# The V eviction of the last 24 tiles moved from ScalarE to VectorE

### Which function is being tuned?

```python
xn = _layernorm(x, axis=-1)                      # x: (2, 8192, 1024)
# attention branch: 16 heads of 64
xn = _rmsnorm(xn, scale1)
qkv = jnp.einsum('bnc,fc->bnf', xn, qkv_w)
phi = lambda t: jnp.exp(-0.5 * t * t)
q, k = (phi(q), phi(k))
kv = jnp.einsum('bhnd,bhne->bhde', k, v)
z = 1.0 / (jnp.einsum('bhnd,bhd->bhn', q, k.sum(2)) + 1e-06)
out = jnp.einsum('bhnd,bhde,bhn->bhne', q, kv, z)
...
# second branch: a gated feed-forward whose inputs and weights
# are rounded to FP4 in blocks of 16 before each product
return x + attention_and_mlp + fp4_ffn
```

### What was edited?

For tiles 40 to 63 the two copies of V from `PC` and `PD` into `vext` are issued on VectorE instead of ScalarE. Their place in the emission order stays the same.

```diff
+        veng = 'scalar' if t < 40 else 'vector'
+        def vcp(e_, dst, src):
+            if hasattr(e_, 'copy'):
+                return e_.copy(dst, src)
+            return e_.tensor_copy(dst, src)
-        oprw(p, 'scalar', lambda sc, vext=vext: sc.copy(
-            vext.ap[:].rearrange("p (h e) -> p h e", e=65)[:, 0:8, 0:64],
+        oprw(p, veng, lambda e_, vext=vext: vcp(
+            e_, vext.ap[:].rearrange("p (h e) -> p h e", e=65)[:, 0:8, 0:64],
             PC.ap[:].rearrange("p (h e) -> p h e", e=64)[:, 0:8, :]),
             reads=[PC], writes=[vext])
-        oprw(p, 'scalar', lambda sc, vext=vext: sc.copy(
-            vext.ap[:].rearrange("p (h e) -> p h e", e=65)[:, 8:16, 0:64],
+        oprw(p, veng, lambda e_, vext=vext: vcp(
+            e_, vext.ap[:].rearrange("p (h e) -> p h e", e=65)[:, 8:16, 0:64],
             PD.ap[:].rearrange("p (h e) -> p h e", e=64)[:, 0:8, :]),
             reads=[PD], writes=[vext])
```

### What does the profiler show before the change?

One profiled execution on the slowest core, in us unless ns is written; L12 is line 12 of the kernel. 1 busy time (PEld: TensorE's weight loads), 2 busy tenths in 40 slices (PEclk: granted clock), 3 DMA queues, 4 the chain that ended last, 5 costly groups with the idle time before them and its releaser, 6 DMA issues.

```text
span 3894.4 us, 28414 instructions; the slowest of 8 cores (3860.8 to 3894.4 us)
## 1 busy us (share of the span) xinstructions
PE 1624.3 (42%) x7488; PEld 713.5 (18%) x7488; DVE 2266.2 (58%) x3865; ACT 763.6 (20%) x1155; POOL 608.2 (16%) x453
## 2 busy tenths in 40 slices
PE   0654555579822112220076565105234334331189
PEld 0322222234411001000022222002111111110033
DVE  2888888873344666663245666531776776777111
ACT  0433333344410001110022222001122112111000
POOL 0222222220000111110012112211122122121000
PEclk9877777789965556655578777557667667665578
DMA  4222122222113111112332111134000000000842
GB/s 162 73 71 67 61 71 73 71 66 65 49 57 78 54 40 49 41 38 89 108 94 77 63 64 66 33 87 96 15 8 15 15 8 15 15 8 15 156 116 87
DMA packets 219655, 237.31 MB, mean 61 GB/s; under 512 B 173028, under 2 KB 173028, under 8 KB 218470
## 3 DMA queue, kind: packets, MB, share of 16 engines
q1 hardware_dynamic: 194502, 151.07, 14.4%
q0 software_dynamic: 13472, 51.92, 4.2%
q10 hardware_dynamic: 11520, 32.51, 2.1%
HBM read 127.46 MB, written 66.58 MB: 50 GB/s over the span
## 4 chain that ended last, share of the span: by engine, by line
DVE 48%; PE 21%; issue 11%; DMA 11%; SPq 3%; POOL 3%; ACT 2%; DVEq 1%; ACTq 0%; POOLq 0%
DVE q_m L376 3%; DVE q_lt L373 3%; DVE q_amax L330 3%; DMA wldB<-conv_wT 3%; DVE q_a L360 2%; DVE q_g L409 2%; DVE q_m L388 2%; DVE q_m L394 2%; DVE q_m L406 2%; DMA wqld<-w_down 2%; DVE q_m L400 2%; DVE q_m L382 2%; PE PA L1000 2%; DVE q_lt L385 2%; DVE q_m L391 2%
## 5 line engine op out<-in xcount | busy, mean ns | idle before, releaser
L355 POOL TENSOR_TENSOR q_ss<-q_sgn,q_hs 128x1024 f32<-128x1024 f32 (+1 forms) x140 | 247.9, 1771 | 1951.2 <-DVE q_hs L346 1109.5
L1000 PE MATMUL PA<-wgT,xqTall 128*128 128x512 bf16 x384 | 113.7, 446 | 733.9 <-ACT hsila L1014 524.5
L373 DVE TENSOR_SCALAR q_lt<-q_a 128x1024 bf16<-128x1024 f32 (+1 forms) x140 | 137.0, 978 | 140.8 <-POOL q_a L360 140.8
L360 DVE TENSOR_TENSOR q_a<-q_a,q_inv 128x1024 f32<-128x1024 f32 (+1 forms) x48 | 92.1, 1918 | 199.5 <-ACT q_a L326 193.4
L575 PE MATMUL PA<-wTs,xTa 128*128 128x512 bf16 x256 | 119.6, 467 | 192.3 <-ACT xTa L570 179.7
L575 PE MATMUL PA<-wTs,xTb 128*128 128x512 bf16 x256 | 120.5, 471 | 168.9 <-ACT xTb L570 151.6
L1000 PEld LDWEIGHTS PA<-wgT,xqTall 128*128 128x128 bf16 x384 | 41.0, 109 | 795.4 <-issue 767.5
L360 POOL TENSOR_TENSOR q_a<-q_a,q_inv 128x1024 f32<-128x1024 f32 x92 | 181.8, 1976 | 0.0
L326 ACT ACTIVATE q_a<-wqld 128x1024 f32<-128x1024 f32 x76 | 71.7, 944 | 463.3 <-DMA wqld<-w_down 224.1
L1078 PE MATMUL PA<-wdT,hqTall 128*128 128x512 bf16 x176 | 79.6, 452 | 168.2 <-DMA hqTall<-hqspill 168.2
L376 DVE TENSOR_SCALAR q_m<-q_a 128x1024 bf16<-128x1024 f32 (+1 forms) x140 | 142.0, 1014 | 0.0
(11 more groups left out here) (242 smaller groups left out, 4569.2 us busy)
## 6 DMA issues: line engine op xcount, KB each, us to landing
xb<-x_all SPq DMA_DIRECT2D x64, 512.0 KB, 4.2
wldB<-conv_wT SPq DMA_DIRECT2D x32, 512.0 KB, 3.6
wld<-qkv_wT SPq DMA_DIRECT2D x8, 1536.0 KB, 6.6
wqld<-w_gate POOLq DMA_DIRECT2D x22, 512.0 KB, 4.5
wqld<-w_up POOLq DMA_DIRECT2D x22, 512.0 KB, 4.4
wqld<-w_down POOLq DMA_DIRECT2D x16, 704.0 KB, 5.2
hqspill<-hq ACTq DMA_DIRECT2D x16, 704.0 KB, 3.1
wgq<-wqout POOLq DMA_DIRECT2D x22, 256.0 KB, 2.5
```

Source lines behind the costliest of these rows:

```text
L355: oprw(p, 'gpsimd', lambda g, NB=NB, W=W, sgn=sgn, hs=hs, ssb=ssb: g.tensor_tensor(ssb.ap[:, 0:W].rearrange("p (a b) -> p a b", b=QB), sgn ...
L360: oprw(p, u_eng, lambda g, NB=NB, W=W, inv=inv, qa=qa: g.tensor_tensor(qa.ap[:, 0:W].rearrange("p (a b) -> p a b", b=QB), qa.ap[:, 0:W].re ...
L373: oprw(p, 'vector', lambda g, W=W, q_a=q_a: g.tensor_scalar(q_lt.ap[:, 0:W], q_a.ap[:, 0:W], 0.25, None, ALU.is_gt), reads=[q_a], writes=[ ...
L1000: oprw(p, 'tensor', lambda T, kc=kc, occ=occ, w=w, pg=pg, t=t: T.matmul(pg.ap[:, 0:w], xqTallC[kc].ap[:, kc * S_core + t * 128:kc * S_core ...
```

### How fast was the old version?

| | |
|---|---|
| time, median of 2 runs | 3955.11 us (3948.21 to 3962.02) |
| the profiled execution's own time | 3895.95 us |
| its span on the slowest core (core 1) | 3894.4 us |
| spans of the 8 cores | 3860.8 to 3894.4 us |
| VectorE busy | 2266.2 us (58%) |
| TensorE matmul busy | 1624.3 us (42%) |
| ScalarE busy | 763.6 us (20%) |
| GpSimd busy | 608.2 us (16%) |
| V evictions on ScalarE (`vexta`, from `PC`) | 32, median 588 ns |
| window 200:400, tiles with weight quantization | VectorE 178.09 of 200 us, TensorE 104.97, clock 0.77 |
| window 880:1080, tiles without it | TensorE 178.87 of 200 us, VectorE 64.69, ScalarE 86.71, clock 1.00 |

### What happened to the run time?

New time over old: 1.0229, so slower.

The changed kernel took 4005.00 us, the median of 11 runs (3968.21 to 4080.62). The kernel before, now over 10 runs, took 3902.72 us (3884.16 to 4003.73). The ratio is 1.0229, with a 95% interval from 1.0185 to 1.0274: slower by 2.3%, which is 89 us of 3902.72. In some executions the cores of one die run at a lower clock, whatever the kernel; the ratio leaves the slowest of these out, while the two medians hold them, which is why the medians lie 102 us apart. The four executions of the changed kernel in which every core was granted 0.706 or more took 3968.21 to 3973.65 us; the three shortest of the kernel before took 3884.16 to 3885.13 us. Of the changed kernel's profiled run (4015.9 us) I read core 5 (clock 0.711), beside core 5 of the kernel before (0.713).

What follows compares the result with a forecast made beforehand. TensorE was taken to set the pace, with VectorE's in-order evictions delaying its xT copies. Waits of 50 + 3, quantization 8.5 and clock falls 27 summed to about 88 us, giving 4042 us, range 4005 to 4068.

Steps and rivals of the forecast that it cites:

- The xT wait: TensorE's wait for the xT copy: 3.3 us more in each of 15 tiles, some 50 us; other tiles add 3 us.
- The weight quantization behind tile 40's copy: VectorE's quantization at tile 40 must wait for V too, moving tile 41's copy by 8 to 9 us.
- The clock: TensorE's idle time grows to about 4.3 us, so its clock falls 15 times at 1.8 us, 27 us.
- The sum of 88 us: Whole slowdown: 50 for xT waits, 3 for other tiles, 8.5 for quantization, 27 for clock, about 88 us.
- The predicted 4042 us: Time of the whole changed kernel, range 4005 to 4068 us; slower by over 2% given 0.63.
- The way to no slowdown beyond 2%: TensorE's clock holds and evictions overlap a little, so the kernel ends near 4012 us; within 2% given 0.36.

### Why was the prediction right in its mechanism and wrong in its level?

The main cause: in the last 24 of the first stage's 64 tiles, the copies of V out of TensorE's accumulators (the evictions) stand on VectorE ahead of the statistics and the normalization of later tiles and of the copy of the next transposed tile to `xT`, the operand that TensorE multiplies next. VectorE runs its instructions in order, so all of it waits for the end of the V products, and TensorE then waits for `xT`. This wait grew from 30.0 to 87.5 us over 24 tiles; slower products behind the longer pauses added 24.2 us, and a longer tail of the stage 9.0 us. It is the place and not the work: with the evictions on VectorE but behind the next xT copy, TensorE waited 30.0 us again and the kernel took 1.0043 of the time before; with the evictions left on ScalarE and on VectorE, in their place, only a copy of one column of the evicted V, it took 1.0277, where the change took 1.0229. The Trainium skill, PSUM — Partial Sum Buffer, section Engine vs sequencer instructions, calls VectorE's queue strictly first in, first out. The trace agrees: VectorE idled 9.33 us in front of an eviction.

Point by point, on core 5 (every fourth tile is the core's own and has a third product, Q, behind V):

- **The xT wait, forecast 3.3 us more in the 15 tiles that follow one without Q, 50 us, and 3 us for the statistics of own tiles and the last two tiles.** Right. The pause behind a tile without Q went from 1.05 to 4.32 us (4.63 where an own tile's statistics are copied too), and behind one with Q it stayed at 1.05 us, since Q's 3.5 us cover it. Without tile 41 the waits grew by 52.1 us.
- **The weight quantization behind tile 40's copy, which with the change must wait for V too, forecast 8 to 9 us.** Too large: TensorE's wait ahead of tile 41 grew from 5.64 to 11.06 us, by 5.4. I had moved the 13.5 us of quantization as they stood. Before, they overlapped GpSimd's products, and two of VectorE's instructions took long; core 5 before:

```profile
863.48 2.42 DVE L385 TENSOR_TENSOR q_lt<-q_lt,q_m 128x1024 bf16<-128x1024 bf16 x1
866.01 2.24 DVE L388 TENSOR_SCALAR q_m<-q_a 128x1024 bf16<-128x1024 f32 x1
```

```profile
863.20 2.16 POOL L355 TENSOR_TENSOR q_ss<-q_sgn,q_hs 128x1024 f32<-128x1024 f32 x1 [15.11 <-DVE q_m L379]
865.33 2.37 POOL L360 TENSOR_TENSOR q_a<-q_a,q_inv 128x1024 f32<-128x1024 f32 x1
```

  In the changed kernel GpSimd was through at 858.2 us, before VectorE began, and the same two took:

```profile
863.37 0.68 DVE L385 TENSOR_TENSOR q_lt<-q_lt,q_m 128x1024 bf16<-128x1024 bf16 x1
864.16 0.69 DVE L388 TENSOR_SCALAR q_m<-q_a 128x1024 bf16<-128x1024 f32 x1
```

  That gave back 3.3 us of the delay. The Trainium skill, SBUF — State Buffer, section Who interferes with whom, says that VectorE and GpSimd share a pair of memory ports: in VectorE's two-port modes one of them holds the pair for a whole instruction, and a VectorE instruction with two SBUF inputs contends with a GpSimd one that reads SBUF. These rows agree: each of the two VectorE instructions ended 0.5 us behind a GpSimd one (865.90 behind 865.36, 868.25 behind 867.70). That the ports are the reason no run here tests.
- **The clock, forecast 15 falls of 1.8 us, 27 us.** Right, slightly large. Behind each of the 15 pauses of 4.31 to 4.77 us 7 or 8 products ran slow. The time from tile 40's `xT` copy to tile 63's grew by 81.7 us; 57.5 of them are waits, and the other 24.2 go to the slow products, 1.6 us a fall. Shown apart: with 12 spare products in each pause the pause was 1.61 to 2.07 us, the products behind it ran at full clock in 14 of the 15 tiles, and the stretch was 23.5 us shorter. The Trainium skill, TensorE: Matmul & The Clock Gate, section HAM oscillation — how this bites in real kernels, describes a loop, there with a wait for DMA in each turn, that falls back to the low clock every time. The trace agrees for the pauses of 4.3 us; behind those of 1.05 us the clock held.
- **The sum of 88 us.** It put a term at nothing: behind the last tile's `xT` copy VectorE still has two weight quantizations to do, which before began beside that tile's products and now wait for its V. The tail, from that copy to VectorE's first work of the next stage, grew from 37.0 to 46.0 us, and with the last tile's evictions alone on VectorE it was 45.7 us. That the sum came out right is in part luck: the 9 us left out nearly match what was too large elsewhere, 4 us in the waits (61.5 forecast) and 3 us in the clock. The trace gives 57.5 + 24.2 + 9.0 = 90.7 us, where 89 were measured.
- **The predicted 4042 us, range 4005 to 4068.** The step that failed is the level to which the 88 us were added. I took the median 3955.11 of two runs, although the profiled execution of the same kernel had taken 3895.95; over ten runs it is 3902.72, 52 us lower. From there the same sum gives 3991. Measured was 4005.00, 37 us under the forecast and at the foot of the range, and the shortest executions show that even this median lies high: 3884.16 to 3885.13 us before and 3968.21 to 3973.65 after, 83 to 90 us apart. The range should have reached down to 3896 + 88 = 3984 at least.
- **The way to no slowdown beyond 2%, that the clock holds and the time ends near 4012 us.** It did not come about: the mean granted clock fell from 1.00 to 0.91 over 880 to 1080 us. That the median came near 4012 is due to the level again.

### What carries over to other kernels?

When an instruction moves to another engine, price its place in that engine's order before its duration: what it waits for, and what behind it had been running ahead. Here 1.4 us of work cost nothing per tile behind the next `xT` copy, 0.3 us a tile ahead of that copy alone, and 3.3 us a tile plus 1.6 us of clock ahead of the look-ahead work as well; look too at what stands behind the last turn of the loop. And with two timed runs and a profiled one that disagree by 1.5%, forecast the difference and let the range span both levels.

### What did the runs show of the hardware that was not expected?

- TensorE's stage was faster with more to do: 12 discarded products in each pause of 4.3 us took 23.5 us off the stretch of 24 tiles, and the granted clock over 880 to 1080 us was 0.98 in place of 0.91.
- Delaying VectorE's work took 3.3 us off it, since it no longer met GpSimd's: 2.42 and 2.24 us became 0.68 and 0.69.
- Pauses of about 2 us went either way, left open. In the run with the discarded products TensorE paused 2.06 or 2.07 us ahead of tile 47 on all eight cores, and on five of them 7 or 8 slow products followed, on three none. Ahead of tile 62 it paused 2.04 us, and slow products followed on seven cores; in the changed kernel itself none followed the pause at that place (2.04 to 2.07 us, cores 4 to 7).
